# Making an MLP's middle rows transposed with plain fp32 products instead of split products and turns

**Trace summary.** One profiled execution on the slowest core, in us unless ns is written; L12 is line 12 of the kernel. 1 busy time (PEld: TensorE's weight loads), 2 busy tenths in 40 slices (PEclk: granted clock), 3 DMA queues, 4 the chain that ended last, 5 costly groups with the idle time before them and its releaser, 6 DMA issues.

```text
span 297.2 us, 6446 instructions; the slowest of 8 cores (293.6 to 297.2 us)
## 1 busy us (share of the span) xinstructions
PE 278.7 (94%) x2442; PEld 240.2 (81%) x2442; DVE 239.3 (81%) x522; ACT 216.7 (73%) x359; POOL 77.2 (26%) x113
## 2 busy tenths in 40 slices
PE   7889949999999999999999999998999999989886
PEld 5678739989999999999999999755566666677676
DVE  3597899999999899898998867687897988945532
ACT  3435498997988899888998883328768878698441
POOL 3135400432233302333023331060099900002020
PEclk9979998999999999999999999999999999999999
DMA  6999483660441344413440000000600000000001
GB/s 137 233 261 341 150 294 129 201 240 18 161 143 42 141 154 161 143 46 136 158 161 0 2 0 2 0 1 11 273 3 2 3 2 0 2 2 1 3 0 38
DMA packets 7649, 28.22 MB, mean 95 GB/s; under 512 B 1089, under 2 KB 3649, under 8 KB 5058
## 3 DMA queue, kind: packets, MB, share of 16 engines
q1 hardware_dynamic: 7618, 27.80, 28.5%
HBM read 27.54 MB, written 0.26 MB: 94 GB/s over the span
## 4 chain that ended last, share of the span: by engine, by line
PE 77%; DVE 8%; ACT 6%; issue 4%; DMA 3%; SPq 1%; DVEq 0%; ACTq 0%
PE pa L510 28%; PE pt L418 11%; PE pq L418 9%; PE pq L599 6%; PE pa L614 5%; PE pq L447 4%; PE pt L542 4%; PE pt L556 3%; DMA x_in_rows<-in_x 3%; PE pa L730 2%; PE pq L710 2%; DVE ring L1173 2%; PE pa L580 1%; ACT edge L841 1%; ACT weight_a L832 1%
## 5 line engine op out<-in xcount | busy, mean ns | idle before, releaser
L510 PE MATMUL pa<-proj_a,weight_a 128*128 128x256 f32 x256 | 75.5, 295 | 0.8 <-DVE weight_b L1090 0.5
L510 PE MATMUL pa<-proj_b,weight_a 128*128 128x256 f32 x256 | 72.8, 284 | 0.0
L510 PE MATMUL pa<-proj_a,weight_b 128*128 128x256 f32 x256 | 72.7, 284 | 0.0
L510 PEld LDWEIGHTS pa<-proj_a,weight_a 128*128 128x128 f32 x256 | 49.4, 193 | 2.8 <-issue 2.8
L510 PEld LDWEIGHTS pa<-proj_b,weight_a 128*128 128x128 f32 x256 | 49.5, 194 | 0.0
L510 PEld LDWEIGHTS pa<-proj_a,weight_b 128*128 128x128 f32 x256 | 49.4, 193 | 0.0
L1090 DVE TENSOR_TENSOR weight_b<-pq,weight_a 128x1024 fp32r<-128x1024 f32 x32 | 39.2, 1225 | 6.7 <-ACT weight_a L832 6.3
L971 ACT ACTIVATE ring<-ring,least 128x1024 f32<-128x1024 f32 x32 | 37.0, 1156 | 7.3 <-DVE least L1173 7.3
L373 POOL TENSOR_TENSOR brstd<-own_var,minus_half 128x1 f32<-128x1 f32 x16 | 8.8, 552 | 121.6 <-DVE own_var L1121 121.6
L418 PE MATMUL pq<-ident,edge 128*128 128x128 f32 x256 | 33.9, 276 | 4.4 <-ACT edge L853 4.1
L418 PE MATMUL pt<-ident,ring 128*128 128x128 f32 x256 | 35.1, 279 | 1.9 <-ACT ring L971 1.1
(11 more groups left out here) (174 smaller groups left out, 518.5 us busy)
## 6 DMA issues: line engine op xcount, KB each, us to landing
adj_in<-in_adj SPq DMA_DIRECT2D x18, 1024.0 KB, 5.5
x_tile<-in_x SPq DMA_DIRECT2D x16, 128.0 KB, 2.2
w<-in_W SPq DMA_DIRECT2D x2, 1024.0 KB, 7.9
x_in_rows<-in_x SPq DMA_DIRECT2D x3, 512.0 KB, 10.2
x_in_rows<-in_x SPq DMA_DIRECT2D x2, 256.0 KB, 3.3
key_value<-in_Wkv SPq DMA_DIRECT2D x1, 512.0 KB, 12.5
last_rows<-in_late_rows SPq DMA_DIRECT2D x1, 512.0 KB, 5.6
w<-in_W SPq DMA_DIRECT2D x1, 256.0 KB, 5.4
```

The source lines that it names most:

```text
L510: last = pe.matmul(pa[:, t % 2, 0:D], weights[:, h, k * P:(k + 1) * P], rows[:, j, :], start=(j == 0 and i == 0), stop=(j == NT - 1 and i ...
```

**Timings so far.**

| | us |
|---|---|
| median of 3 runs (298.43, 300.53, 320.13) | 300.53 |
| profiled execution | 299.01 |
| its span, slowest core | 297.2 |
| TensorE busy | 278.7 (94%) |
| VectorE busy | 239.3 (81%) |
| ScalarE busy | 216.7 (73%) |
| GpSimd busy | 77.2 (26%) |
| chain that ended last, TensorE's share | 77% |

**Reference program.**

```
ctx = einsum("hts,shd->thd", probs, v).reshape(T, D)     # T = 2048, D = 256
attn = ctx @ Wo + bo
ht = layer_norm(ht + attn, ln2_scale, ln2_bias)          # "post" in the kernel
ff = gelu(ht @ W1) @ W2                                  # W1: 256 x 1024, W2: 1024 x 256
return ht + ff                                           # x is added outside
```

**Change tried.** The middle rows are made transposed: each product has a 128 x 128 block of `w1` stationary and the transposed post rows (128 columns) moving, in plain fp32, so that `pq` holds hidden features on the partitions and rows on the columns. GELU output is then already in the layout that the second product needs; it is not turned, and its two parts are made from `hidden` in SBUF and not from PSUM. The post rows and `w1` are no longer split; `w1` keeps a buffer of its own.

```diff
-        post_a, post_b = (sb(n, [P, KC, ROWS], F32R) for n in ("post_a", "post_b"))
+        postT = sb("postT", [P, KC, ROWS])
...
-            for piece in range(8):
+            for piece in range(4):
                 weight_parts(piece)
...
             def hidden_of(t, half):
-                here = slice(half * BANK, (half + 1) * BANK)
                 pe.wait_ge(D_postcopied, t + 1)
-                pe.wait_ge(weight_parts_made, 2 * 8)
+                pe.wait_ge(ffn_in, 32)
                 after(pe, D_gelu, 2 * (t - 1) + half + 1)
-                products = [(post_a, w1_a), (post_a, w1_b), (post_b, w1_a)]
-                for i, (rows, weight) in enumerate(products):
-                    if rows is post_b:
-                        pe.wait_ge(D_post_parts, t + 1)
-                    for c in range(KC):
-                        last = pe.matmul(pq[:, 0, here], rows[:, c, t * P:(t + 1) * P], weight[:, c, here],
-                                         start=(i == 0 and c == 0), stop=(i == len(products) - 1 and c == KC - 1))
-                last.then_inc(D_hidden, 1)
-
-            def turn_hidden(t, half):
...
                 for k in range(CH):
                     m = half * CH + k
-                    last = turn(pt[:, half, k * P:(k + 1) * P], hidden[:, t, m * P:(m + 1) * P])
-                last.then_inc(D_hidden_turned, 1)
+                    for c in range(KC):
+                        last = pe.matmul(pq[:, 0, m * P:(m + 1) * P], w1[:, c, m * P:(m + 1) * P], postT[:, c, t * P:(t + 1) * P],
+                                         start=(c == 0), stop=(c == KC - 1))
+                last.then_inc(D_hidden, 1)
...
             hidden_of(0, 1)
-            turn_hidden(0, 0)
-            turn_hidden(0, 1)
             turn_post(1)
...
             hidden_of(1, 0)
             hidden_of(1, 1)
-            turn_hidden(1, 0)
-            for m in (CH, CH + 1):
-                weigh_hidden(0, m)
-            turn_hidden(1, 1)
-            for m in (CH + 2, CH + 3):
+            for m in range(CH, MC):
                 last = weigh_hidden(0, m)
...
             def high_hidden(t, half):
-                act.wait_ge(D_hidden_turned, 2 * t + half + 1)
-                act.copy(hidden_a[:, half * CH:(half + 1) * CH, t * P:(t + 1) * P], pt[:, half, :].rearrange("p (m n) -> p m n", n=P)).then_inc(D_hidden_high, 1)
+                act.wait_ge(D_gelu, 2 * t + half + 1)
+                here = hidden[:, t, half * BANK:(half + 1) * BANK].rearrange("p (m n) -> p m n", n=P)
+                act.copy(hidden_a[:, half * CH:(half + 1) * CH, t * P:(t + 1) * P], here).then_inc(D_hidden_high, 1)
...
-            def low_post(t):
-                dve.wait_ge(D_postcopied, t + 1)
-                here = slice(t * P, (t + 1) * P)
-                dve.tensor_tensor(post_b[:, :, here], pq[:, 1, 0:D].rearrange("p (c n) -> p c n", n=P), post_a[:, :, here].bitcast(F32), ALU.subtract).then_inc(D_post_parts, 1)
-
             def low_hidden(t, half):
...
-                dve.tensor_tensor(hidden_b[here], pt[:, half, :].rearrange("p (m n) -> p m n", n=P), hidden_a[here].bitcast(F32), ALU.subtract).then_inc(D_hidden_low, 1)
+                dve.tensor_tensor(hidden_b[here], hidden[:, t, half * BANK:(half + 1) * BANK].rearrange("p (m n) -> p m n", n=P), hidden_a[here].bitcast(F32), ALU.subtract).then_inc(D_hidden_low, 1)
```

More of the change, by code:

```diff
@@ L165, in build @@
         whole = ExitStack()
-        w1, w2 = sb("w1", [P, KC, HID], scope=whole), sb("w2", [P, MC, D], scope=whole)
+        w2 = sb("w2", [P, MC, D], scope=whole)
         whole.close()
-        w1_b, w2_b = sb("w1_b", [P, KC, HID], F32R), sb("w2_b", [P, MC, D], F32R)
-        w1_a, w2_a = sb("w1_a", [P, KC, HID], F32R), sb("w2_a", [P, MC, D], F32R)
+        w2_b, w2_a = sb("w2_b", [P, MC, D], F32R), sb("w2_a", [P, MC, D], F32R)
+        w1 = sb("w1", [P, KC, HID])
         hidden_a, hidden_b = (sb(n, [P, MC, ROWS], F32R) for n in ("hidden_a", "hidden_b"))
-        post_a, post_b = (sb(n, [P, KC, ROWS], F32R) for n in ("post_a", "post_b"))
+        postT = sb("postT", [P, KC, ROWS])
         pq = ps("pq", [P, 2, WIDE])
@@ L202, in build @@
             "C_qk C_least C_probs C_T C_even C_odd C_av C_contextT C_turned C_unscaled C_recip C_ctx")
-        D_hidden_turned, D_hidden_high, D_hidden_low = sems("D_hidden_turned D_hidden_high D_hidden_low")
-        D_turned, D_copied, D_attn, D_step, D_base, D_var, D_root, D_post, D_total, D_postT, D_postcopied, D_hidden, D_gelu, D_ff, D_out, D_post_parts = sems(
-            "D_turned D_copied D_attn D_step D_base D_var D_root D_post D_total D_postT D_postcopied D_hidden D_gelu D_ff D_out D_post_parts")
+        D_hidden_high, D_hidden_low = sems("D_hidden_high D_hidden_low")
+        D_turned, D_copied, D_attn, D_step, D_base, D_var, D_root, D_post, D_total, D_postT, D_postcopied, D_hidden, D_gelu, D_ff, D_out = sems(
+            "D_turned D_copied D_attn D_step D_base D_var D_root D_post D_total D_postT D_postcopied D_hidden D_gelu D_ff D_out")
         LATE = 2 * 16
@@ L392, in weight_parts @@
             def weight_parts(piece):
-                here = slice(piece % 4 * (KC * HID // 4), (piece % 4 + 1) * (KC * HID // 4))
-                whole, part_a, part_b = (w[:].rearrange("p c n -> p (c n)")[:, here] for w in ((w1, w1_a, w1_b), (w2, w2_a, w2_b))[piece // 4])
+                here = slice(piece * (MC * D // 4), (piece + 1) * (MC * D // 4))
+                whole, part_a, part_b = (w[:].rearrange("p c n -> p (c n)")[:, here] for w in (w2, w2_a, w2_b))
                 pool.wait_ge(ffn_in, 32)
@@ L679, in turn_context_rows @@
                     pe.wait_ge(D_postcopied, t)
-                    pe.wait_ge(D_post_parts, t)
                 for c in range(KC):
@@ L700, in hidden_of @@
             def hidden_of(t, half):
-                here = slice(half * BANK, (half + 1) * BANK)
                 pe.wait_ge(D_postcopied, t + 1)
-                pe.wait_ge(weight_parts_made, 2 * 8)
+                pe.wait_ge(ffn_in, 32)
                 after(pe, D_gelu, 2 * (t - 1) + half + 1)
-                products = [(post_a, w1_a), (post_a, w1_b), (post_b, w1_a)]
-                for i, (rows, weight) in enumerate(products):
-                    if rows is post_b:
-                        pe.wait_ge(D_post_parts, t + 1)
-                    for c in range(KC):
-                        last = pe.matmul(pq[:, 0, here], rows[:, c, t * P:(t + 1) * P], weight[:, c, here],
-                                         start=(i == 0 and c == 0), stop=(i == len(products) - 1 and c == KC - 1))
-                last.then_inc(D_hidden, 1)
-            def turn_hidden(t, half):
[L715 to L720, removed]
                 for k in range(CH):
                     m = half * CH + k
-                    last = turn(pt[:, half, k * P:(k + 1) * P], hidden[:, t, m * P:(m + 1) * P])
-                last.then_inc(D_hidden_turned, 1)
+                    for c in range(KC):
+                        last = pe.matmul(pq[:, 0, m * P:(m + 1) * P], w1[:, c, m * P:(m + 1) * P], postT[:, c, t * P:(t + 1) * P],
+                                         start=(c == 0), stop=(c == KC - 1))
+                last.then_inc(D_hidden, 1)
             def weigh_hidden(t, m):
                 pe.wait_ge(D_hidden_low, 2 * t + m // CH + 1)
+                pe.wait_ge(weight_parts_made, 2 * 4)
                 products = [(hidden_a, w2_a), (hidden_a, w2_b), (hidden_b, w2_a)]
@@ L982, in copy_context_rows, with copy_post @@
                 act.copy(contextTT[:, t, :], pq[:, 1, 0:D]).then_inc(D_copied, 1)
-            def high_post(t):
+            def copy_post(t):
                 act.wait_ge(D_postT, t + 1)
-                act.copy(post_a[:, :, t * P:(t + 1) * P], pq[:, 1, 0:D].rearrange("p (c n) -> p c n", n=P)).then_inc(D_postcopied, 1)
+                act.copy(postT[:, :, t * P:(t + 1) * P], pq[:, 1, 0:D].rearrange("p (c n) -> p c n", n=P)).then_inc(D_postcopied, 1)
             def gelu(t, half):
@@ L1004, in _ @@
                 if n == UNITS:
-                    high_post(0)
+                    copy_post(0)
                 exponentiate(n, 1)
@@ L1021, in _ @@
             high_hidden(0, 1)
-            high_post(1)
+            copy_post(1)
             gelu(1, 0)
@@ L1308, in _ @@
             for n in C_STEPS:
-                if n == UNITS:
-                    low_post(0)
                 copy_odd(n, 1)
@@ L1328, in _ @@
             low_hidden(0, 1)
-            low_post(1)
             low_hidden(1, 0)
```

**Outcome.** New time over old: 1.0116, so slower.

| | before | changed |
|---|---|---|
| median, us (20 runs each) | 300.08 | 303.37 |
| lowest to highest, us | 297.76 to 320.13 | 300.99 to 306.13 |
| ratio to before | | 1.0116, 95% interval 1.0087 to 1.0145 |
| TensorE busy in the profile, us | 278.7 | 282.2 |

The kernel became slower by 1.16%, about 3.5 us, with an interval of 2.6 to 4.4 us. The forecast was 300.4 us, 298.2 to 302.8. TensorE's busy time is that of the slowest core of each profile, core 6 before and core 5 after.

A forecast was written before the change was run, and what follows sets the result against it. TensorE was taken to bound the whole tail. Second post turn +0.6 us, second rows' products +0.85, removed turns -0.3 make +1.1 us on about 299.3 us: 300.4 us expected, range 298.2 to 302.8.

The forecast's parts named there:

- That the removed turns return nothing: First row tile: its two turns of middle rows were hidden behind the GELU, so removing them returns nothing.
- The start of the sum: Whole kernel: undisturbed runs of the kernel before lie near 299.3 us, to which the forecast change was added.
- The price of a new product: First-weight products: 16 records at about 0.11 us make 1.8 us per half against 1.38, +0.85 us for the second rows.
- four half-sized sets of first-weight products: TensorE's tail from the second post turn: four such sets, two turns of middle rows, then the second weight, hardly a gap.
- The delay of the second post turn: First rows: GELU, rounding and subtraction hold up VectorE's post row, so the second post turn starts 0.6 us later.
- the second set: First rows: the product set following the one ahead of the context turn adds 0.4 us.
- What the removed second turns give back: Second rows: the 0.44 us turn leaves the chain twice; TensorE idles some 0.8 us, so about 0.3 of 0.88 returns.
- The opposite chances: Whole kernel: ways to clearly slower (311 us) or not slower; over 2% slower had chance 0.04, over 2% faster 0.03.
- short fp32 products fail to hide their weight loads: First-weight products: 64 records cost 0.28 us each instead of 0.11, some 10 us more, 311 us; over 2% slower 0.04.
- a quieter GpSimd speeds up attention: Stage C: gains a microsecond from the quieter GpSimd, so the kernel ends not slower; no separate chance given.

**Why the prediction was wrong.**

The main cause first. Taking out the turns (transpositions on TensorE) of the first row tile's middle rows left TensorE idle for 2.31 us in one piece, and its granted clock then fell to half for 3.4 us, nearly all of it work. The MLP's stretch, from the first first-weight product to the last product, grew by 3.02 us on one and the same core (16.84 us before, 19.86 us after): 1.56 us of that are the clock, and 1.46 us are the price of the new products, net of what the removed turns of the second row tile give back. With eight unused turns put back in the old place the stretch took 18.30 us and the clock stayed at full rate on all eight cores. The median span of all cores in all runs tells the same: 295.4 us for the kernel before, 298.6 us for the changed kernel, 297.0 us with the eight turns put back. The times of the slowest core agree in direction (medians 302.34 us and 301.62 us), but their scatter is too wide for the size.

**That the removed turns return nothing: the step that failed.** The prediction reasoned that the turns of the first middle rows lay in time in which TensorE waited anyway, so that taking them out would be worth 0. They did lie in that wait, and the turn of the second row tile's post rows comes no sooner without them: 7.77 us after the start of the stretch in the changed kernel, 7.78 us with eight turns put back. But they were what TensorE did during the wait. Without them it idled 2.31 us in one piece, where it had idled 0.93 us, and on that core about 0.9 us after it resumed the granted clock fell from 1.00 to 0.50 and stayed there for 3.4 us of solid work. Twelve second-weight products that the change does not touch rose from 1.43 to 2.10 us, and the 32 new records (a plain fp32 product leaves two records) took 4.49 us where the kernel with the turns put back needs 3.59 us. The prediction priced every record at the full clock. Taking the turns out of the kernel before alone, with its split products kept (its first rows then enter the second product unturned), also brought the clock down on six of eight cores and made the kernel 1.3 us slower (ratio 1.0044, interval 1.0011 to 1.0076). The same eight turns placed later, ahead of the last second-weight products, bought nothing: 302.59 us, a median span of 298.6 us, and the clock low on all eight cores.

The Trainium skill, page "TensorE: Matmul & The Clock Gate", section "What's actually happening", says that the default state is the throttled one and that activity releases it, with 1.2 and 2.4 GHz as the two levels. These traces agree: the rows show only 1.00 and 0.50, windows in between being mixtures of the two, and with the same new products the clock fell behind 2.3 us of idleness and not behind two pieces of 0.25 and 0.98 us.

**The start of the sum was low.** The forecast counted from 299.3 us for the kernel before, taken from the few runs at hand then; the median of 20 runs is 300.08 us. Of the 3.0 us between 300.4 us and the measured 303.37 us, 0.8 us are this.

**The price of a new product was right.** Sixteen plain fp32 records of 128 columns were put at 1.8 us a half; they measured 1.87 and 1.80 us in the first rows and 3.59 us for two halves with the turns kept, against 1.47, 1.40 and 2.76 us for the split products of before. That is +0.83 us in the second rows, where +0.85 was forecast. (The prediction spoke of four half-sized sets of first-weight products behind the second post turn. There are two, the 12 records of 2.76 us; four is the count of the whole MLP. Its sum used two.)

**The delay of the second post turn was nearly right.** The turn of the second row tile's post rows was put 0.6 us later and came 0.75 us later (7.02 to 7.77 us from the first set). From the start of the first product set to the output projection 0.31 us more passed, where 0.2 was expected (277.75 to 279.98 us before, 275.42 to 277.96 us after); the second set added its full 0.40 us.

**What the removed second turns give back was put too high.** The turns of the second row tile's middle rows cost 0.88 us; 0.3 us were expected back, 0.13 us came (5.20 to 5.07 us from the end of the first-weight products to the last product). As argued, GELU, rounding and subtraction one after another took their place. The prediction put the idle time at 0.8 us, which does not follow from its own figures: 0.60 + 0.6 + 0.69 less 1.4 us of products is 0.49 us, and 0.49 us is what TensorE waited. That would leave 0.39 us. The rest went into the same 36 second-weight products, which the prediction did not count: their two sets took 1.43 + 3.15 us in the chain, against 0.72 + 3.60 us before, 0.26 us more. The wait itself has part in that: with the eight unused turns directly ahead of them and no wait, the last 24 products took 2.88 us and not 3.15.

**The opposite chances did not occur.** One was that short fp32 products fail to hide their weight loads, at 0.28 us a record; at the full clock 3.59 us for 32 records is 0.112 us each. The other was that a quieter GpSimd speeds up attention; nothing of it shows: the MLP starts at 276.2 us on average of eight cores before and at 276.5 us after.

So the direction was right, and on a term that is real, the price of the new products; but 1.1 us forecast became 3.5 us (2.6 to 4.4) measured. With its terms rightly sized, but the clock left out, the sum would have been 1.46 us; the clock's 1.56 us makes 3.0. The rest up to 3.5 us lies within the interval and was not traced to a cause.

**What to carry to other kernels.**

Work of TensorE that lies in a wait is not free to remove. Before counting it as worth nothing, ask how long TensorE then idles and how much solid work stands right behind the idle stretch: here 2.3 us of idleness cost 1.56 us of the work after it, more than any other single term. Whether the length of the longest piece counts or the idle time in all was not separated: the turns put back shortened both, the one from 2.31 to 0.98 us, the other from 2.31 to 1.23 us. When a kernel gets slower than its instructions account for, compare the same unchanged instruction in both traces; a changed duration points at the clock, and the granted clock in short windows settles it.

**What was not expected of the hardware.**

- The clock mostly did not fall during the idle stretch but behind it: in the changed kernel it read 1.00 throughout the 2.3 us of idleness on core 6, and 0.50 from about 0.9 us after work had resumed. Most other cores fell 0.2 to 1.6 us after work had resumed, and three, in later profiles, less than 0.4 us ahead of it.
- Wherever in this it fell, the half clock lasted the same: 3.41 or 3.42 us behind this wait on every core of every profile in which it fell.
- The same gap does not always cost. In the kernel before without its turns of the first row tile, cores 0 and 7 kept the full clock over a gap of 2.3 us, with 1.43 + 2.75 us for the two sets behind it, while the six other cores fell. In the changed kernel, in both of its profiles, and with the turns placed late, all eight cores fell each time. What decides it stays open.
- TensorE's speed behind the gap changed the time more than its count of instructions: the kernel with 8 more turns than the changed one was faster, by 1.6 us in the median span of all cores.
